# Second cross-attention of a two-layer fp32 kernel: DVE's reciprocals last in a slot, and four pieces of the layer's tail one slot later

## The chip, the cores and the metric

The kernel runs on one core of a Trainium2 chip. The metric is the device time of one execution in microseconds (us), the median of several runs. Engines are named as the profile names them: PE (TensorE matmul; PEld its weight loads), DVE (VectorE), ACT (ScalarE), POOL (GpSimd), SP (SyncE, which here only issues transfers).

## What is computed

The reference runs two layers over an input of 4 batches of 512 tokens with 128 features. Each layer is a cross-attention to a context and then a mixture of experts, both added to the input. The change touches the attention of the second layer alone:

```python
def _L1_xattn_ref(x, y, Wq, bq, Wk, bk, Wv, bv, W1, b1, W2, b2):
    q = (x @ Wq + bq).reshape(B, N, NUM_HEADS, HEAD_DIM)      # 16 heads of 8
    k = (y @ Wk + bk).reshape(B, M, NUM_HEADS, HEAD_DIM)      # M = 154
    v = (y @ Wv + bv).reshape(B, M, NUM_HEADS, HEAD_DIM)
    scores = jnp.einsum('bnhd,bmhd->bhnm', q, k) * scale
    attn = jax.nn.softmax(scores, axis=-1)
    out = jnp.einsum('bhnm,bmhd->bnhd', attn, v).reshape(B, N, IMAGE_DIM)
    h = jax.nn.relu(out @ W1 + b1)
    return h @ W2 + b2
...
x = x + _L1_xattn_ref(_layernorm(x), ctx_768, ...)
x = x + _L1_ffn_ref(_layernorm(x), ...)                       # gate: logits = x @ gate_weight.T
```

## The kernel before

Five programs, one for each engine, are written out by hand and meet through semaphores; no scheduler reorders them. The second attention (`attention1_pool`, `attention1_scalar`, `attention1_vector`, `attention1_tensor`) goes through the four batches (called chunks in the code), and in each through 16 heads as 4 groups `g` of 4 heads `i`. One head is a **slot** `(g, i)`. Batch 0 and batch 3 are written out; batches 1 and 2 are one hardware loop. `post` is 1 where a batch stands before this one, whose tail is then worked off in this one's slots, and `nxt` is 1 where one follows, whose queries and keys are made ahead.

What a slot does on each engine:

- **PE**: `score` of the next head (4 products into one of two pairs of PSUM banks; its halves wait for the exponentials of the head two before), at `i == 0` `mix` of the group two before (5 products with the values, L1918 and L1920; waits for the copies of all that group's turned heads), `turn_head` of the same head one group back (4 transposes, L1908, into one of two banks; after the fourth head also the group's `rests`), then the **events** of the slot from the table `layer1_slots`.
- **DVE**: `scan` (two maxima over the scores, L1750), `recip` of the head before (L1755; waits until ACT has ended that head's exponentials), `turn_out` (the copy of a turned head from PSUM, L1761; at the end of a group also of `rests`), then its part of the events of the slot before.
- **ACT**: 4 exponentials with their sums (L1671), and after the second one its part of the events of the slot before.
- **POOL**: `norm_head`, which multiplies a head's probabilities by the reciprocals (L1544 and L1545); in slots (1, 1) to (2, 0) of a batch with a next one, ahead of it, `spread_keys` (L1537, the keys of the batch after); in slot (2, 1), ahead of it, `rstd` (L523).

The events all go through one PSUM bank, `work1`, one after the other: each one's product on PE waits until DVE or ACT has emptied the bank from the one before (`work1_free`). Those of the tail of the batch before are W1a, W1b and W2 (the two layers behind the attention; DVE's part of W2 adds it to `x_tok`, and takes mean and variance of the rows, L696 to L701), XN (the turn of the normalised rows `xn_out`, L1873, which ACT and DVE split into `xt_bhi` and `xt_blo`), LT (the gate product, L491 to L493 with `gate_hi`, `gate_lo`; DVE copies it to `gate_rows`, L1739, and POOL keeps 8 rows of it by `keep_logits`, L1551) and LTT (its turn, L1878, L1743). Q0 to Q3 are the queries of the next batch (PE L491 to L493 with `xt_a`, ACT L1620, DVE L1722), K0, K1 its keys, V and VR this batch's values.

The normalised rows come about in three steps: DVE's part of W2 ends with `rstd_out` = variance + eps (L701) in slot (2, 0); POOL raises it to the power -0.5 in place (`rstd`, L523); DVE's `out_second` (L708, four of them) waits for that and writes `xn_out`.

A slot of DVE in `attention1_vector` reads:

```python
scan(b, g, i)
if i:
    recip(b, g, i - 1)
elif begun:
    recip(b, g - 1, GH - 1)
for args in turns:
    turn_out(*args)
for event in waiting:
    use(event, b, uses, before)
...
if post and (g, i) == (2, 1):
    out_second(b - 1, b + 3 * BATCH)
```

Of the kernel before, what the change touches and what calls it, by code (L numbers as in the profile page):

```python
# [137 lines left out]
def layer1_slots(post, nxt):  # L138

    return {
        (0, 0): ["Q3"], (0, 1): ["K0"] * nxt, (0, 2): ["K1"] * nxt, (0, 3): [],
        (1, 0): ["V", "VR"], (1, 1): ["W1a"] * post, (1, 2): ["W1b"] * post, (1, 3): ["W2"] * post,
        (2, 0): [], (2, 1): [], (2, 2): ["XN"] * post, (2, 3): ["LT"] * post,
        (3, 0): ["Q0"] * nxt, (3, 1): ["Q1"] * nxt, (3, 2): ["Q2"] * nxt, (3, 3): ["LTT"] * post,
    }


# [9 lines left out]
def program(nc, a, out):  # L160
# [8 lines left out]
    with stack:  # L169
# [272 lines left out]
        def chunks(eng, body):  # L442

            body(0, 0, 1)
            with eng.Fori(1, BATCH - 1) as b:
                body(b, 1, 1)
            body(BATCH - 1, 1, 0)
# [32 lines left out]
        def settled(eng):  # L480

            eng.wait_ge(x_loaded, 16)
# [37 lines left out]
        def rstd(pool, n, r):  # L520

            pool.wait_ge(var_ready, n)
            nc.gpsimd.tensor_tensor(r[:], r[:], minus_half[:], ALU.pow).then_inc(rstd_ready, 1)  # L523
# [970 lines left out]
        def uses1_before(b):  # L1494

            if isinstance(b, int) and b == 0:
                return n_first
            if isinstance(b, int) and b == BATCH:
                return n_first + n_one + n_each * (BATCH - 2) + n_last
            return (b - 1) * n_each + (n_first + n_one)  # L1500
# [3 lines left out]
        def key_slot(b, ahead=0):  # L1504

            if isinstance(b, int):
                return (b + ahead + 2) % 3
            return b if ahead else b - 1
# [17 lines left out]
        def attention1_pool(pool):  # L1526
            def split_keys(n, hi_ready):

                pool.wait_ge(hi_ready, n)
                nc.gpsimd.tensor_tensor(kq[:], kf[:], khi[:].bitcast(F32), ALU.subtract).then_inc(kq_ready, 1)  # L1530

            def spread_keys(b, i, n, ahead=0):

                settled(pool)
                pool.wait_ge(kq_ready, n)
                dst = keys1[:, bass.ds(key_slot(b, ahead), 1), GH * i:GH * i + GH, :].rearrange("p a h j -> p (a h) j")
                last = nc.gpsimd.tensor_tensor(dst, kq[:, i, :].bitcast(F32).unsqueeze(1).to_broadcast([P, GH, CTX]),  # L1537
                                               head_mask[:].unsqueeze(2).to_broadcast([P, GH, CTX]), ALU.mult)
                last.then_inc(keys_ready, 1)

            def norm_head(b, g, i):
                pool.wait_ge(recip1_ready, 16 * b + (4 * g + i + 1))
                rows, r = probs1[g % 2][:, i, :, :], rden[g % 2][:, i, :].unsqueeze(2)
                nc.gpsimd.tensor_tensor(rests1[g % 2][:, :, i, 0:REM], rows[:, :, MAIN:CTX], r.to_broadcast([P, NT, REM]), ALU.mult)  # L1544
                nc.gpsimd.tensor_tensor(rows[:, :, 0:MAIN], rows[:, :, 0:MAIN], r.to_broadcast([P, NT, MAIN]), ALU.mult)\  # L1545
                    .then_inc(probs1_normed, 1)

            def keep_logits(b, ready):
                settled(pool)
                pool.wait_ge(work1_free, ready)  # L1550
                nc.gpsimd.tensor_copy(logits_t[:, bass.ds(b, 1), :].rearrange("p a n -> p (a n)"), gate_rows[0:E1, :])\  # L1551
                    .then_inc(logits_kept, 1)

            def first():

                pool.wait_ge(l1_loaded, L1_LOADS)
                split_keys(1, khi_ready)
                for i in range(QUADS):
                    spread_keys(0, i, 1)
                pool.wait_ge(y_out, BATCH)  # L1560
                for n in range(2):
                    nc.gpsimd.memset(rests1[n][:, :, :, REM:RPAD], 0.0).then_inc(l1_const, 1)
                nc.gpsimd.memset(v1_main[:], 0.0).then_inc(l1_const, 1)
                nc.gpsimd.memset(v1_rem[:], 0.0).then_inc(l1_const, 1)

                nc.gpsimd.tensor_copy(ctx_cur[:], ctx_all[:, 0, 0:C_KEY]).then_inc(ctx_ready, 1)

            def body(b, post, nxt):
                if post:
                    settled(pool)  # L1570
                    pool.wait_ge(work1_free, uses1_before(b))
                    nc.gpsimd.tensor_copy(ctx_cur[:], ctx_all[:, bass.ds(b, 1), 0:C_KEY].rearrange("p a n -> p (a n)"))\
                        .then_inc(ctx_ready, 1)
                for g in range(GROUPS):
                    for i in range(GH):
                        step = GH * g + i
                        if nxt and step == 4:
                            pool.wait_ge(keys_ready, QUADS * b + QUADS)
                            split_keys(b + 2, khi_ready)
                        if nxt and 5 <= step < 5 + QUADS:  # L1580
                            spread_keys(b, step - 5, b + 2, ahead=1)
                        if post and (g, i) == (2, 1):
                            rstd(pool, b + 3 * BATCH, rstd_out)
                        if post and (g, i) == (3, 1):
                            keep_logits(b - 1, uses1_before(b) + USES1[post, nxt]["LT"])
                        norm_head(b, g, i)
                        if not post:
                            xa_ends[0]((g, i))

            xa_ends = []  # L1590

            def main(xa_end):
                xa_ends.append(xa_end)
                chunks(pool, body)

            def end(event):
                if event == "rstd":
                    rstd(pool, 4 * BATCH, rstd_out)
                else:
                    keep_logits(BATCH - 1, uses1_before(BATCH) + END_USES1["LT"])  # L1600
            return first, main, end
# [103 lines left out]
        def attention1_vector(dve):  # L1705
# [40 lines left out]
            def scan(b, g, i):  # L1746
                for half in range(2):
                    t = slice(2 * half, 2 * half + 2)
                    dve.wait_ge(scores1_ready, 32 * b + (8 * g + 2 * i + half + 1))
                    nc.vector.tensor_reduce(neg_max[g % 2][:, i, t], scores[i % 2][:, t, 0:CTX], AX.X, ALU.max, negate=True)\  # L1750
                        .then_inc(scores1_scanned, 1)
# [5 lines left out]
            def turn_out(b, g, i):  # L1757
                u = 5 * (g % 4) + i
                dve.wait_ge(turned1, 20 * b + (5 * g + i + 1))
                dst = probs1_t[:, i, :] if i < GH else probs1_rt[:]  # L1760
                nc.vector.tensor_copy(dst, turn[u % 2]).then_inc(turned1_out, 1)  # L1761
# [5 lines left out]
            def body(b, post, nxt):  # L1767
                begins = isinstance(b, int) and b == 0
                slots, uses, before = layer1_slots(post, nxt), USES1[post, nxt], uses1_before(b)
                vec.begin(base[0] if begins else base[0] + (b - 1) * LN_MARKS)  # L1770
                waiting, turns = [], []
                for g in range(GROUPS):
                    for i in range(GH):
                        begun = not (begins and g == 0)
                        scan(b, g, i)
                        if i:
                            recip(b, g, i - 1)
                        elif begun:
                            recip(b, g - 1, GH - 1)
                        for args in turns:  # L1780
                            turn_out(*args)
                        for event in waiting:
                            use(event, b, uses, before)
                        waiting = slots[g, i]
                        turns = [(b, g - 1, i)] * begun + [(b, g - 1, GH)] * (begun and i == GH - 1)
                        if post and (g, i) == (2, 1):
                            out_second(b - 1, b + 3 * BATCH)
                        if not post:
                            xa_ends[0]((g, i))
# [4 lines that stand above are left out]
# [688 lines left out]
```

## Time and profile before

| | us |
|---|---|
| runs of the kernel before | 878.06, 874.02, 878.06 (median 878.06) |
| the profiled execution | 878.74 |
| its span, first to last instruction | 876.1 |
| busy in the span: PE, DVE, ACT, POOL | 785.7, 596.7, 542.3, 449.7 |
| second attention, first to last exponential | 455.5 to 635.7 |
| batches 0 to 3 in it, by their first scan on DVE | 454.92, 495.62, 545.45, 593.67 |

The profile is of one execution. A line of its timeline has the start in us from the span's start, the duration, the engine, the line of the program, the operation, what it writes and reads, how many such instructions were merged, and in brackets how long the engine had been idle just before and which instruction's end released it. The durations of PE are modelled, those of POOL are rough; distances from start to start are firmer.

### The profile page before, as it was taken

Reading aid. Unit: us, or ns where it says so; the run is one execution under the profiler, and the core shown is the slowest. Engines: PE = TensorE matmul, PEld = TensorE weight load, DVE = VectorE, ACT = ScalarE, POOL = GpSimd, SP = SyncE. Lnnn points to the kernel's source line nnn. Section 1 sums busy time; section 2 is a strip of 40 time slices with the busy share of each in tenths; the row PEclk is TensorE's granted clock in tenths of the full one; section 3 lists DMA queues with packets and bytes.
Section 4 is the critical chain, followed back from the end, with each engine's and each line's share of the span. In section 5 each row is a group of like instructions: output and inputs, shape, how many; then the busy total and the mean of one; then the engine's idle time right before and its main releaser. Section 6 shows DMA issues by size and latency. Waiting matters only on the chain.

```text
span 876.1 us, 14259 instructions
## 1 busy us (share of the span) xinstructions
PE 785.7 (90%) x4105; PEld 586.7 (67%) x4105; DVE 596.7 (68%) x1455; ACT 542.3 (62%) x1665; POOL 449.7 (51%) x554
## 2 busy tenths in 40 slices
PE   8899999999998987999978788888877789999997
PEld 6776676676676766777766555655545566878785
DVE  2566757758473765776856757677747985868785
ACT  1366656656653654555568666757556666878785
POOL 1335443534333864666678574755544433645462
PEclk9879999999999998999987998989899998999999
DMA  9400000300000242323600000000000011212120
GB/s 210 183 1 1 1 1 1 98 1 3 1 1 1 98 120 89 120 96 120 244 20 1 1 1 1 0 0 1 1 1 0 1 50 51 73 55 83 35 68 25
DMA packets 18779, 40.72 MB, mean 46 GB/s; under 512 B 2656, under 2 KB 9056, under 8 KB 18336
## 3 DMA queue, kind: packets, MB, share of 16 engines
q1 hardware_dynamic: 16688, 36.81, 12.9%
q10 hardware_dynamic: 2032, 3.20, 1.5%
q8 instruction: 28, 0.46, 0.2%
q14 instruction: 31, 0.25, 0.1%
HBM read 38.76 MB, written 1.25 MB: 46 GB/s over the span
## 4 chain that ended last, share of the span: by engine, by line
PE 49%; DVE 17%; POOL 13%; issue 12%; ACT 6%; DMA 1%; POOLq 1%; SPq 0%; DVEq 0%; ACTq 0%
POOL h_lo L1384 7%; PE psum L491 6%; PE psum L492 5%; PE psum L493 5%; PE psum L1029 3%; PE psum L1056 3%; PE psum L1027 3%; PE psum L2075 3%; PE psum L2076 3%; POOL probs L1545 3%; PE psum L2077 3%; PE psum L1109 2%; PE psum L1035 2%; ACT probs L1671 2%; DVE below L2272 1%
## 5 line engine op out<-in xcount | busy, mean ns | idle before, releaser
L1671 ACT ACTIVATE probs<-psum,neg_max 128x154 f32<-128x154 f32 x256 | 96.8, 404 | 41.8 <-DVE neg_max L1750 41.7
L1384 POOL TENSOR_TENSOR h_lo<-h,h_hi 128x512 fp32r<-128x512 f32 x68 | 87.8, 1292 | 51.8 <-ACT h_hi L1327 51.5
L671 ACT ACTIVATE probs<-psum,neg_max 128x150 f32<-128x150 f32 x256 | 94.9, 392 | 14.9 <-DVE neg_max L785 14.8
L2213 POOL TENSOR_TENSOR h_lo<-h,h_hi 128x512 fp32r<-128x512 f32 x48 | 63.7, 1327 | 72.1 <-ACT h_hi L2164 72.1
L2306 DVE TENSOR_TENSOR h<-psum,shares 128x512 f32<-128x512 f32 x96 | 65.5, 688 | 28.7 <-ACT psum L2154 26.5
L542 POOL TENSOR_TENSOR rests<-probs,rden 128x88 f32<-128x88 f32 x64 | 21.4, 334 | 101.0 <-DVE rden L813 100.8
L2154 ACT ACTIVATE psum<-psum,b_cols 128x512 f32<-128x512 f32 x96 | 63.3, 660 | 14.9 <-PE psum L493 12.7
L819 DVE COPY probs_t<-psum 128x512 f32<-128x512 f32 x64 | 43.3, 678 | 35.1 <-PE psum L1109 35.0
L1545 POOL TENSOR_TENSOR probs<-probs,rden 128x512 f32<-128x512 f32 x64 | 66.6, 1041 | 0.0
L544 POOL TENSOR_TENSOR probs<-probs,rden 128x512 f32<-128x512 f32 x64 | 66.6, 1041 | 0.0
L2164 ACT ACTIVATE h_hi<-h 128x512 fp32r<-128x512 f32 x96 | 59.8, 624 | 6.4 <-DVE h L2306 6.3
L1349 ACT ACTIVATE psum<-psum 128x512 f32<-128x512 f32 x64 | 37.2, 581 | 42.6 <-PE psum L493 42.1
L1452 DVE TENSOR_TENSOR gated<-psum,shares 128x512 f32<-128x512 f32 x64 | 44.0, 688 | 25.3 <-ACT psum L1349 24.9
L491 PE MATMUL psum<-xt_bhi,w_both 128*128 (+1 forms) x136 | 56.8, 418 | 4.9 <-ACT psum L1349 3.1
L1750 DVE TENSOR_REDUCE neg_max<-psum 128x2 f32<-128x308 f32 x128 | 54.9, 471 | 7.0 <-PE psum L1895 6.7
L785 DVE TENSOR_REDUCE neg_max<-psum 128x2 f32<-128x300 f32 x128 | 54.3, 462 | 7.7 <-PE psum L493 6.4
L1544 POOL TENSOR_TENSOR rests<-probs,rden 128x104 f32<-128x104 f32 x64 | 23.1, 360 | 70.3 <-DVE rden L1755 69.8
L1327 ACT ACTIVATE h_hi<-h 128x512 fp32r<-128x512 f32 x68 | 42.6, 626 | 25.4 <-DVE h L1457 20.2
L1895 PE MATMUL psum<-keys,q 128*128 128x154 f32 (+1 forms) x256 | 51.1, 323 | 7.1 <-ACT probs L1671 5.2
L1761 DVE COPY probs_t<-psum 128x512 f32<-128x512 f32 x64 | 42.9, 675 | 20.5 <-PE psum L1908 20.4
L1671 ACT ACTIVATION_READ_ACCUMULATOR probs<-psum,neg_max 128x1 f32 x256 | 56.6, 221 | 0.0
L492 PE MATMUL psum<-xt_blo,w_both 128*128 (+1 forms) x136 | 54.8, 403 | 0.0
(260 smaller groups left out, 2315.9 us busy)
## 6 DMA issues: line engine op xcount, KB each, us to landing
shares<-share_dram SPq DMA_DIRECT2D x32, 512.0 KB, 3.7
shares<-share_dram SPq DMA_DIRECT2D x24, 256.0 KB, 3.4
raw<-in_w SPq DMA_DIRECT2D x2, 2048.0 KB, 11.3
raw<-in_w SPq DMA_DIRECT2D x1, 3264.0 KB, 13.2
share_first<-share_dram SPq DMA_DIRECT2D x8, 256.0 KB, 3.2
x_tok<-in_x SPq DMA_DIRECT2D x4, 256.0 KB, 15.6
out<-x_tok SPq DMA_DIRECT2D x4, 256.0 KB, 3.1
wq_t<-in_wq_t ACTq DMA_DIRECT2D x1, 512.0 KB, 4.0
```

What stands on the lines that cost most here:

```text
L491: nc.tensor.matmul(dst, w[0], x[0], start=True, stop=False)
L492: nc.tensor.matmul(dst, w[0], x[1], start=False, stop=False)
L544: nc.gpsimd.tensor_tensor(rows[:, :, 0:MAIN], rows[:, :, 0:MAIN], r.to_broadcast([P, NT, MAIN]), ALU.mult)\
L671: last = nc.scalar.activation(probs[g % 2][:, head, t, :], scores0[t][:, h, :], ACT.Exp, bias=neg_max[g % 2][:, head, t:t + 1], accum_out= ...
L1384: nc.gpsimd.tensor_tensor(h0_lo[e % SPLITS][:], h0[e % 2][:], h0_hi[e % SPLITS][:].bitcast(F32), ALU.subtract)\
L1545: nc.gpsimd.tensor_tensor(rows[:, :, 0:MAIN], rows[:, :, 0:MAIN], r.to_broadcast([P, NT, MAIN]), ALU.mult)\
L1671: last = nc.scalar.activation(probs1[g % 2][:, i, t, :], scores[i % 2][:, t, 0:CTX], ACT.Exp, bias=neg_max[g % 2][:, i, t:t + 1], accum_ou ...
L1750: nc.vector.tensor_reduce(neg_max[g % 2][:, i, t], scores[i % 2][:, t, 0:CTX], AX.X, ALU.max, negate=True)\
L2154: nc.scalar.activation(dst, up1[u % 4], ACT.Gelu_apprx_tanh, bias=b1_cols[:, u:u + 1]).then_inc(gelu_done, 1)
L2164: nc.scalar.activation(h1_hi[u % 4][:], src[:], ACT.Copy).then_inc(h1_hi_done, 1)
L2213: engine.tensor_tensor(h1_lo[u % 4][:], src[u % 4][:], h1_hi[u % 4][:].bitcast(F32), ALU.subtract)\
L2306: nc.vector.tensor_tensor(h1[u % 4][:], act1_held[u % 2], shares1[:, e % RING1, :], ALU.mult).then_inc(h1_done, 1)
```

## The change

Two orders are changed, and nothing that is computed.

On DVE a slot's `recip` now stands last, behind the copies of turned heads and behind the slot's events. And of the tail of the batch before, four pieces move: `out_second` from slot (2, 1) to (2, 2), XN from (2, 2) to (2, 3), LT from (2, 3) to (3, 0), there behind Q0 where there is a next batch, and POOL's `keep_logits` from (3, 1) to (3, 2). POOL's `rstd` stays in slot (2, 1).

```diff
-        (2, 0): [], (2, 1): [], (2, 2): ["XN"] * post, (2, 3): ["LT"] * post,
-        (3, 0): ["Q0"] * nxt, (3, 1): ["Q1"] * nxt, (3, 2): ["Q2"] * nxt, (3, 3): ["LTT"] * post,
+        (2, 0): [], (2, 1): [], (2, 2): [], (2, 3): ["XN"] * post,
+        (3, 0): ["Q0"] * nxt + ["LT"] * post, (3, 1): ["Q1"] * nxt, (3, 2): ["Q2"] * nxt, (3, 3): ["LTT"] * post,
...
-                        if post and (g, i) == (3, 1):
+                        if post and (g, i) == (3, 2):
                             keep_logits(b - 1, uses1_before(b) + USES1[post, nxt]["LT"])
...
                         scan(b, g, i)
+                        for args in turns:
+                            turn_out(*args)
+                        for event in waiting:
+                            use(event, b, uses, before)
                         if i:
                             recip(b, g, i - 1)
                         elif begun:
                             recip(b, g - 1, GH - 1)
-                        for args in turns:
-                            turn_out(*args)
-                        for event in waiting:
-                            use(event, b, uses, before)
                         waiting = slots[g, i]
                         turns = [(b, g - 1, i)] * begun + [(b, g - 1, GH)] * (begun and i == GH - 1)
-                        if post and (g, i) == (2, 1):
+                        if post and (g, i) == (2, 2):
                             out_second(b - 1, b + 3 * BATCH)
```

DVE in batch 3, from the end of its part of W2 in slot (2, 0) to the normalised rows; the loop of batches 1 and 2 has the same order with register instructions between:

```order
 L701 TENSOR_SCALAR rstd_out<-moments 128x4
-L1750 TENSOR_REDUCE neg_max<-psum 128x2 x2
-L1755 RECIPROCAL rden<-den 128x4
-L1761 COPY probs_t<-psum 128x512
+L1755 RECIPROCAL rden<-den 128x4
+L1750 TENSOR_REDUCE neg_max<-psum 128x2 x2
+L1761 COPY probs_t<-psum 128x512
+L1755 RECIPROCAL rden<-den 128x4
+L1750 TENSOR_REDUCE neg_max<-psum 128x2 x2
+L1761 COPY probs_t<-psum 128x512
+L1755 RECIPROCAL rden<-den 128x4
 L708 TENSOR_SCALAR xn_out<-x_tok,moments,rstd_out 128x128 x4
```

The first reciprocal with a plus is that of head (1, 3), which stood ahead of W2 before; between `rstd_out` and `xn_out` there are now two scans and two copies instead of one of each.

PE in the loop of batches 1 and 2, at the end of group 2 (slot (2, 3)), where `rests` of the group before are turned:

```order
 L1908 MATMUL psum<-ident,rests_1 128x128 x4
 L1845 REGISTER_ALU
-L491 ISA
-L491 MATMUL psum<-xt_bhi,gate_hi 128x512
-L492 REGISTER_ALU
-L492 MATMUL psum<-xt_blo,gate_hi 128x512
-L493 MATMUL psum<-xt_bhi,gate_lo 128x512
+L1873 MATMUL psum<-ident,xn_out 128x128 x4
 L1894 REGISTER_ALU
 L1895 ISA
```

The turn XN takes the place of the gate product LT, ahead of the scores of head (3, 1) (L1895).

PE in the same loop, in slot (3, 0), behind the query product Q0:

```order
 L492 MATMUL psum<-xt_a_lo,wq_hi 128x512
 L493 MATMUL psum<-xt_a_hi,wq_lo 128x512
+L1845 REGISTER_ALU
+L491 ISA
+L491 MATMUL psum<-xt_bhi,gate_hi 128x512
+L492 REGISTER_ALU
+L492 MATMUL psum<-xt_blo,gate_hi 128x512
+L493 MATMUL psum<-xt_bhi,gate_lo 128x512
 L1894 REGISTER_ALU
 L1895 ISA
```

LT, which needs `work1` emptied of Q0, now stands ahead of the scores of head (3, 2). POOL's order changes only in `keep_logits`; SP's not at all.

## Rows read from the trace of the kernel before

**Rows 1.** Busy time by stage, all of the second attention but its last heads; columns after the length: PE, PEld, DVE, ACT, POOL busy (instructions), granted clock, DMA
```profile
455.00:640.00 185.00, 150.22 (x904) 106.22 (x903) 131.57 (x341) 125.52 (x577) 114.74 (x158) 0.89 0.00 1
```
**Rows 2.** Who waited for whom, 455 to 642 us: total, times, longest
```profile
DVE xn_out L708 <- POOL rstd_out L523: 5.7, 3, 1.9
```
**Rows 3.** Timeline of DVE, batch 2, slots (0, 3) to (1, 0)
```profile
553.61 0.18 DVE L1755 RECIPROCAL rden<-den 128x4 f32<-128x4 f32 x1 [0.28 <-ACT probs L1671]
...
555.65 0.18 DVE L1755 RECIPROCAL rden<-den 128x4 f32<-128x4 f32 x1 [0.48 <-ACT probs L1671]
...
556.35 0.68 DVE L1761 COPY probs_rt<-psum 128x512 f32<-128x512 f32 x1
```
**Rows 4.** Timeline of PE, the mix in slot (1, 0) of batches 1 and 2
```profile
506.74 1.90 PE L1918 MATMUL psum<-probs_t,v_main 128*32 128x512 f32 x8 [0.97 <-DVE probs_rt L1761]
...
508.56 1.95 PE L1920 MATMUL psum<-probs_rt,v_rem 128*128 128x512 f32 x2
...
557.09 1.06 PE L1918 MATMUL psum<-probs_t,v_main 128*32 128x512 f32 x8 [0.97 <-DVE probs_rt L1761]
```
**Rows 5.** Timeline of DVE, batch 2, slots (2, 0) to (2, 3)
```profile
567.20 0.18 DVE L1755 RECIPROCAL rden<-den 128x4 f32<-128x4 f32 x1 [0.50 <-ACT probs L1671]
...
571.01 0.86 DVE L1750 TENSOR_REDUCE neg_max<-psum 128x2 f32<-128x308 f32 x2
571.79 0.17 DVE L1755 RECIPROCAL rden<-den 128x4 f32<-128x4 f32 x1
571.88 0.66 DVE L1761 COPY probs_t<-psum 128x512 f32<-128x512 f32 x1
574.40 1.12 DVE L708 TENSOR_SCALAR xn_out<-x_tok,moments,rstd_out 128x128 f32 x4 [1.86 <-POOL rstd_out L523]
575.43 0.85 DVE L1750 TENSOR_REDUCE neg_max<-psum 128x2 f32<-128x308 f32 x2
...
576.87 0.85 DVE L1750 TENSOR_REDUCE neg_max<-psum 128x2 f32<-128x308 f32 x2
```
**Rows 6.** Timeline of POOL in the same stretch
```profile
569.64 1.21 POOL L1537 TENSOR_TENSOR keys<-kq,head_mask 128x616 f32 x1
572.04 0.36 POOL L1544 TENSOR_TENSOR rests<-probs,rden 128x104 f32<-128x104 f32 x1 [1.19 <-DVE rden L1755]
...
573.35 1.01 POOL L523 TENSOR_TENSOR rstd_out<-rstd_out,minus_half 128x4 f32<-128x4 f32 x1
```
**Rows 7.** Timeline of PE in the same stretch: the turn XN
```profile
575.64 1.11 PE L1873 MATMUL psum<-ident,xn_out 128*128 128x128 f32 x4 [1.58 <-DVE xn_out L708]
```
**Rows 8.** Busy time by stretch behind XN's wait, batches 2 and 1 (columns as in Rows 1)
```profile
575.60:581.90 6.30, 6.09 (x23) 5.11 (x23) 5.78 (x15) 5.15 (x25) 4.08 (x6) 0.50 0.00 0
...
527.40:534.10 6.70, 6.32 (x26) 4.78 (x28) 6.17 (x16) 5.13 (x26) 4.08 (x6) 0.50 0.01 2
```
**Rows 9.** Timeline of all engines, batch 2, slots (3, 0) to (3, 2)
```profile
581.54 0.68 DVE L1739 COPY gate_rows<-psum 128x512 f32<-128x512 f32 x1
582.04 1.06 PE L1918 MATMUL psum<-probs_t,v_main 128*32 128x512 f32 x8
...
584.35 0.48 PE L491 MATMUL psum<-xt_a_hi,wq_hi 128*128 x1
...
585.33 0.69 ACT L1620 ACTIVATE q<-psum,cols 128x512 fp32r<-128x512 f32 x1 [1.84 <-PE psum L493]
...
586.05 0.76 DVE L1722 SCALAR_TENSOR_TENSOR q<-psum,cols,q 64x512 fp32r<-64x512 f32 x1 [0.72 <-ACT q L1620]
...
586.84 0.86 DVE L1750 TENSOR_REDUCE neg_max<-psum 128x2 f32<-128x308 f32 x2
```
**Rows 10.** Timeline of PE, the mix in slot (3, 0) of batch 3
```profile
628.66 1.56 PE L1918 MATMUL psum<-probs_t,v_main 128*32 128x512 f32 x8
```
**Rows 11.** Timeline of PE: the turn of `rests`, batches 1 and 2, in slots (0, 3) and (2, 3)
```profile
504.10 0.66 PE L1908 MATMUL psum<-ident,rests 128*128 128x128 f32 x4
...
578.94 1.06 PE L1908 MATMUL psum<-ident,rests 128*128 128x128 f32 x4
```

## The prediction

> **What bounds it now.** I read the busy time by stage first, to see whether an engine is full in the second attention. None is: of 185 us PE has 150, DVE 132, ACT 126, POOL 115, at a mean clock of 0.89 [rows 1]. So the stage is a chain that passes from engine to engine, and what ends each wait counts. The list of waits gives the one that the change aims at: DVE idles 5.7 us in three waits for POOL's `rstd`, once in each of batches 1 to 3 [rows 2]. Then I read the timelines of the stretches whose order changes; times below are batch 2's unless another is named.
>
> In slot (1, 0) DVE waits 0.48 us for ACT ahead of its reciprocal, 0.28 in the slot before, and the copy of `rests` that opens the mix comes behind both [rows 3]. The mix itself starts when that copy ends [rows 4]. In slot (2, 1) the row to see is `xn_out` at 574.40, released by POOL after 1.86 us [rows 5]; POOL had begun head (2, 0) only when DVE's reciprocal at 571.79 was out, and `rstd` stands behind it [rows 6]. PE waits 1.58 us for XN behind `xn_out` [rows 7], and behind that wait the granted clock stands at 0.50, half of 2.4 GHz, for 6.3 to 6.7 us; batch 3 shows the same [rows 8].
>
> **The parts and their prices.** A minus is time gained.
>
> *Reciprocals behind the copies, slots (0, 2) to (1, 0) of batches 1 and 2.* ACT is full there (keys K0 and K1 beside the exponentials), so its end stays. But the copies no longer stand behind 0.28 + 0.48 us of waiting and one reciprocal [rows 3]: the copy of `rests` ends, and the mix starts, 0.8 earlier. ACT's next exponentials, the values and W1a to W2 all hang on that mix: -0.8 twice. Batch 1's mix was also slow, 1.90 and 1.95 for its two products against 1.06, with the clock falling in it after a 0.97 wait [rows 4]. That wait shrinks; whether the slow mix (1.7) goes with it the rows don't tell, as batch 2 had the same wait and no fall. Bounds 0 and -1.7; I take half, -0.85.
>
> *The reciprocal of head (1, 3)* is the one that hurts. It stood at 567.20, ahead of W2 [rows 5]; now it stands behind W2's whole part on DVE, just ahead of the scan at 571.01. POOL runs in order and has behind it: head (1, 3), 1.31 (start to start of the rows at 572.04 and 573.35), the last `spread_keys` 1.21, head (2, 0) 1.31, `rstd` 1.01 [rows 6], plus about 0.25 from a reciprocal to POOL's start: 5.1 us. So `xn_out` starts 5.1 after that scan's time, at 576.1 instead of 574.40, before the 0.8 of above. DVE has by then done a second scan, copy and reciprocal, 1.44 from scan to scan [rows 5]. The scan of slot (2, 3) is thus 1.7 - 1.44 = 0.3 later: +0.3 twice. The wait that the change covers comes back in these two batches, at about its old length. Batch 3 has no keys to spread, and head (1, 3) hides behind the scan; there only the copy of 0.6 comes ahead of the reciprocal of (2, 0): `xn_out` 0.6 later, 1.44 done ahead, -0.8.
>
> *XN and LT one slot later.* From the scan of (2, 3) at 576.87 to the mix in (3, 0) at 582.04 are 5.2 us now [rows 5, 9], with XN, its split, LT and the copy of the gate rows in between. Without LT and its copy, at full clock, I count 3.6: two scans of 0.77 with two copies of 0.58, then the copy of `rests` 0.6 and a reciprocal, start to start. The mix is 1.6 earlier: -1.6 in each batch. In batches 1 and 2 that is given back. LT needs `work1` emptied of Q0, which DVE does at 586.81 [rows 9], and PE holds the scores of (3, 2) behind LT, DVE its scan. Added between Q0's DVE part and that scan: LT, 0.98 like Q0's product (584.35 to 585.33), a release of 0.05, the copy 0.6, a reciprocal 0.09: +1.7 [rows 9]. In batch 3 there is no Q0 and the copy of the turned head runs beside LT: +1.1. Its mix also began at half clock, 1.56 for 1.06 [rows 10]: -0.5.
>
> *`keep_logits`* on POOL goes one slot later; POOL is busy 115 of 185 us [rows 1], and only the second mixture reads those rows, so it is costed at nothing. No transfer moves, and SP's queue is as before.
>
> Up to here: batches 1 and 2, -0.8 + 0.3 - 1.6 + 1.7 = -0.4 each; batch 3, -0.8 - 1.6 + 1.1 - 0.5 = -1.8; batch 1's mix -0.85. Together -3.4.
>
> *Reciprocals that now cost.* In the query slots and behind each mix DVE waits anyway, and the reciprocal stood inside that wait for nothing. Behind the event it delays the next scan by 0.09, from its start at 571.79 to that of the copy at 571.88 [rows 5]. Behind the mixes the copy ahead of the mix gains the same 0.09; in some eight query slots nothing returns it: +0.7. The Trainium skill, page "VectorE: DVE Perf Modes", section "The DRAIN you can't avoid", says that the next operation does not start until the pipe has emptied. By that each reciprocal would cost its whole 0.17 [rows 5], 1.4 in all, and the time would be 881.7; the rows show the copy starting before the reciprocal's end, so I keep 0.09.
>
> *PE's clock.* This decides the sign. PE's wait for XN goes, but a longer one takes its place. From the scan of (2, 1) at 571.01 to the end of PE's work that follows from it, 574.06 (575.64 less the 1.58 idle [rows 7]), are 3.05 us. The scan of (2, 2) now comes at about 571.8, so PE is out of work at 574.85. Its next turn, that of `rests`, needs the copy behind the scan of (2, 3), which waits for `xn_out`: 576.4, plus 0.77 and 0.6, 577.8. PE idles about 3 us in batches 1 and 2, and by the same count 2 us in batch 3, where now it is 1.58. After all three of the present waits, the clock fell [rows 8]. What stands behind the wait now is the turn of `rests` (1.06 for 0.66 at half clock [rows 11]), XN and the scores at a like loss, and the mix (3.8 for 2.1 [rows 4]): 2.8 at most if all of it runs at half clock, nothing if the clock holds. As the clock came back within 6.7 us [rows 8], and these four take about that long at the low level, I take 1.7 for batches 1 and 2 and 1.4 for batch 3: +4.8. The Trainium skill, page "Perfetto Trace Analysis", section "Matmul Optimizations", says that the matmul engine scales its power by its use, so matmuls should come back to back in batches. By that rule the change costs what this term says, and without it the time would be 875.4; the trace agrees with the rule, with 0.50 behind each of the three waits.
>
> *PE's new wait for Q0.* From the end of Q0's product to the end of DVE's part, 585.3 to 586.8, PE now stands still 1.5 us ahead of LT [rows 9]. That is near XN's 1.58, and a fall there would slow Q1 and Q2 by 0.75 each (0.98 in the ratio 1.90 to 1.06): bounds 0 and 1.5, in two batches. Dense work stands on both sides, so I take a quarter, +0.4 twice.
>
> **Sum.** -3.4 + 0.7 + 4.8 + 0.8 = +2.9, say 3. The profiled execution took 878.74, so one like it would take 881.7. It lies 0.7 above the median of 878.06; my time for the median is 881.0.
>
> **Rivals.**
>
> 1. *The clock holds* behind the longer wait and the one for Q0. For it: waits of 0.97 pass both ways [rows 4]. Against it: three of three at 1.58 [rows 7, 8]. Without 4.8 and 0.8: 875.4.
> 2. *`rstd` comes early and the clock holds.* If POOL's queue behind head (1, 3) is not what ends the wait, `xn_out` starts 1.05 earlier in batches 1 and 2: 875.4 - 2.1 = 873.3. Against it: POOL runs in order, and its rows leave no gap to do this in.
> 3. *Slower: the low clock lasts* through the whole of the mix in all three batches and returns at the wait for Q0. Its place is slots (2, 3) to (3, 2), its point PE idle for 3 us instead of 1.58. All four pieces at half clock add 1.1, 1.1 and 1.4, the query products 1.1 in each of two batches: 881.0 + 5.8 = 886.8.
> 4. *The change moves only work that nobody waits for*, and just the 0.7 of reciprocals shows: 878.8. Against it: the waits of rows 3, 5 and 7 lie on DVE's and PE's way.
>
> **How the numbers follow.** A measurement of this kernel can tell about 0.5%, 4.4 us, from no change: 873.7 to 882.5. The forecast has a chance of 0.50, spread by its clock terms over 877 to 884.5: 0.36 within the bound, 0.14 slower. Rival 1 has 0.17, of which 0.05 fall under 873.7 by batch 1's mix; rival 2 has 0.08, faster; rival 3 has 0.17, slower; rival 4 has 0.08, the same. Faster 0.13, same 0.56, slower 0.31. The range 875 to 886 leaves out rival 2, the lower part of rival 1 and half of rival 3, about 0.2.
>
> **What would show it.** Right: DVE's wait for `rstd` still some 2 us in batches 1 and 2, and 1 in batch 3; POOL's head (1, 3) starting behind `rstd_out`'s row; the mix of slot (1, 0) 0.8 earlier after its batch's first scan; PE idle 2 to 3 us ahead of the turn of `rests` in slot (2, 3), then a clock of 0.50 into the mix; the product with `gate_hi` 1.5 us behind Q0's. Wrong: `xn_out` without a wait, a clock at 1.00 from slot (2, 1) to (3, 2), or ACT idle in slots (0, 2) to (1, 0).

## The result, and the profile of the changed kernel

| | before | changed |
|---|---|---|
| median (lowest to highest) of 9 runs each, us | 876.79 (873.45 to 879.94) | 882.54 (880.33 to 884.70) |
| ratio of the times, 95% interval | | 1.0074 [1.0055, 1.0094] |
| the profiled execution, its own time, us | 878.74 | 883.15 |
| its span, us | 876.1 | 880.5 |
| second attention by batch, us: 0, 1, 2, 3 | 40.70, 49.83, 48.22, 48.61 | 42.48, 49.70, 51.41, 49.48 |

The changed kernel is slower by 0.74%, some 6.5 us (the medians differ by 5.75 us); the prediction said 3 us. The last row of the table runs from the first scan of a batch on DVE to that of the next, and in batch 3 to the last copy of `rests`: +1.78, -0.13, +3.19 and +0.87, together +5.7 us. The stage begins 2.4 us earlier in the profile after, and what follows it is 1.1 us longer; the change touches neither.

The list of waits, from 455 to 648 us (total, times, longest), stands against [rows 2]:

```profile
PE psum L1908 <- DVE probs_t L1761: 13.1, 10, 3.8
...
DVE xn_out L708 <- POOL rstd_out L523: 5.2, 3, 2.1
...
DVE gate_rows L1739 <- PE psum L493: 2.3, 2, 1.1
...
DVE rden L1755 <- ACT probs L1671: 1.2, 2, 1.0
```

The wait for `rstd` is still there, 5.2 for 5.7 us. DVE's wait for ACT ahead of the reciprocals has gone from 9.7 to 1.2 us. New among PE's longest waits are those of up to 3.8 us for a copied head.

DVE in batch 2, from the reciprocal of head (1, 3) to the scan of slot (2, 3); it answers to [rows 5]:

```profile
570.82 0.17 DVE L1755 RECIPROCAL rden<-den 128x4 f32<-128x4 f32 x1
570.90 0.83 DVE L1750 TENSOR_REDUCE neg_max<-psum 128x2 f32<-128x308 f32 x2
571.65 0.68 DVE L1761 COPY probs_t<-psum 128x512 f32<-128x512 f32 x1
...
573.68 0.16 DVE L1755 RECIPROCAL rden<-den 128x4 f32<-128x4 f32 x1
575.91 1.89 DVE L708 TENSOR_SCALAR xn_out<-x_tok,moments,rstd_out 128x128 f32 x4 [2.07 <-POOL rstd_out L523]
577.72 0.85 DVE L1750 TENSOR_REDUCE neg_max<-psum 128x2 f32<-128x308 f32 x2
```

POOL in the same stretch, against [rows 6]:

```profile
571.07 0.36 POOL L1544 TENSOR_TENSOR rests<-probs,rden 128x104 f32<-128x104 f32 x1 [2.86 <-DVE rden L1755]
...
572.38 1.22 POOL L1537 TENSOR_TENSOR keys<-kq,head_mask 128x616 f32 x1
573.56 0.36 POOL L1544 TENSOR_TENSOR rests<-probs,rden 128x104 f32<-128x104 f32 x1
...
574.87 1.01 POOL L523 TENSOR_TENSOR rstd_out<-rstd_out,minus_half 128x4 f32<-128x4 f32 x1
575.85 0.36 POOL L1544 TENSOR_TENSOR rests<-probs,rden 128x104 f32<-128x104 f32 x1
576.16 1.04 POOL L1545 TENSOR_TENSOR probs<-probs,rden 128x512 f32<-128x512 f32 x1
```

Two things are to be seen. POOL's queue (head (1, 3), keys, head (2, 0), `rstd`) runs without a gap from 571.07, and `xn_out` starts 5.01 us after the scan of slot (2, 1). And `xn_out` takes 1.89 us where it took 1.12: this time POOL has a reciprocal left, and starts head (2, 1) at 575.85, beside it. It is so in all four batches (1.87, 1.89, 1.89, 1.84). One instruction of the four carries it; here it is alone:

```profile
576.21 1.08 DVE L708 TENSOR_SCALAR xn_out<-x_tok,moments,rstd_out 128x128 f32 x1
```

It starts 0.05 us behind POOL's `probs` row of 576.16, and ends 0.09 us after that row's end at 577.20; alone such an instruction takes 0.34 us. The kernel before had such a row already, outside the second attention: the same four instructions for the last batch take 3.15 us, beside two of POOL's that take 1.26 us each and start at 656.42 and 657.70:

```profile
656.41 3.15 DVE L708 TENSOR_SCALAR xn_out<-x_tok,moments,rstd_out 128x128 f32<-128x128 f32 x4 [0.97 <-POOL rstd_out L523]
```

PE in batch 2, from slot (2, 2) to the product with `gate_hi`, against [rows 7, 9, 11]:

```profile
574.80 0.61 PE L1908 MATMUL psum<-ident,probs 128*128 128x128 f32 x4
579.23 1.12 PE L1908 MATMUL psum<-ident,rests 128*128 128x128 f32 x4 [3.81 <-DVE probs_t L1761]
580.13 1.06 PE L1873 MATMUL psum<-ident,xn_out 128*128 128x128 f32 x4
580.85 1.12 PE L1895 MATMUL psum<-keys,q 128*128 x4
581.89 1.33 PE L1918 MATMUL psum<-probs_t,v_main 128*32 128x512 f32 x8
...
587.07 0.49 PE L491 MATMUL psum<-xt_bhi,gate_hi 128*128 x1 [1.66 <-DVE q L1722]
```

Stretches with their granted clock (columns as in [rows 1]), in order of time: behind that wait in batch 1, the first mix of batch 2, behind that wait in batch 2, from the mix over the wait for Q0 in batch 2, and behind that wait in batch 3:

```profile
524.50:530.50 6.00, 2.89 (x16) 2.73 (x20) 5.13 (x13) 3.13 (x15) 2.45 (x4) 0.50 0.01 3
...
545.00:548.00 3.00, 3.00 (x12) 0.89 (x11) 1.38 (x5) 2.34 (x12) 1.67 (x3) 0.50 0.00 0
...
579.00:582.00 3.00, 2.77 (x16) 2.64 (x20) 2.19 (x6) 2.23 (x11) 1.36 (x2) 0.51 0.00 0
582.50:592.00 9.50, 6.83 (x41) 4.47 (x34) 5.87 (x14) 4.62 (x20) 2.85 (x5) 1.00 0.00 0
627.00:633.50 6.50, 6.15 (x22) 3.46 (x23) 3.85 (x10) 4.61 (x23) 2.71 (x4) 0.50 0.01 3
```

The clock stands at half behind PE's long wait in all three batches, at 1.00 over the wait for Q0, and at half once more in batch 2's first mix.

### The profile page after: what moved, and what is told of

Its sections match the earlier page's. It is cut to its first block, busy times and chain, and to the rows that moved or that the text cites. A ratio compares the mean times of both kernels' runs of the same rounds, so it can differ in the third digit from the quotient of the medians.

```text
span 880.5 us, 14259 instructions
## 1 busy us (share of the span) xinstructions
PE 783.1 (89%) x4105; PEld 585.4 (66%) x4105; DVE 599.7 (68%) x1455; ACT 542.8 (62%) x1665; POOL 449.8 (51%) x554
## 4 chain that ended last, share of the span: by engine, by line
PE 51%; DVE 17%; POOL 13%; issue 11%; ACT 6%; DMA 1%; POOLq 1%; SPq 0%; DVEq 0%; ACTq 0%
POOL h_lo L1384 6%; PE psum L491 6%; PE psum L493 6%; PE psum L492 5%; PE psum L1029 3%; PE psum L1056 3%; PE psum L1027 3%; PE psum L2075 3%; PE psum L2077 3%; POOL probs L1545 3%; PE psum L2076 3%; PE psum L1109 3%; ACT probs L1671 2%; PE psum L1035 2%; DVE xn_out L708 1%
## 5 line engine op out<-in xcount | busy, mean ns | idle before, releaser
L1895 PE MATMUL psum<-keys,q 128*128 128x154 f32 (+1 forms) x256 | 50.5, 319 | 7.9 <-ACT probs L1671 6.3
L491 PE MATMUL psum<-xt_bhi,w1s_hi 128*128 (+1 forms) x128 | 53.7, 420 | 1.3 <-ACT psum L2154 1.3
```

The lines of the kernel that those rows point to most:

```text
L491: nc.tensor.matmul(dst, w[0], x[0], start=True, stop=False)
```

## The experiments

The profile gave a theory: three things cost time that the prediction had at nothing or too low. (a) `xn_out` is slowed by a head that POOL runs beside it. (b) POOL's queue, held back by the late reciprocal of head (1, 3), keeps the wait for `rstd`. (c) A reciprocal behind DVE's part of a query product costs more than 0.09 us. The rivals were that `xn_out` is slow for its place and not for POOL, and that the moved XN and LT, with PE's clock, are the whole loss. Ratios below are to the kernel before, run on the same chip.

**One half of the change at a time.** The reciprocals last in a slot, behind `turn_out` and the event, with the tail (xn_out, XN, LT, logits) where it was:

```diff
 scan(b, g, i)
-if i:
-    recip(b, g, i - 1)
-elif begun:
-    recip(b, g - 1, GH - 1)
...
+if i:
+    recip(b, g, i - 1)
+elif begun:
+    recip(b, g - 1, GH - 1)
```

> Only the reciprocals go last in a slot; XN, LT, the normalised output and the logits stay in their old slots. Theory (the normalised output takes 1.87 us instead of 1.12 us where POOL normalises a head at the same time): in batches 1 to 3 POOL has no reciprocal left to start a head with behind rstd, so xn_out takes 1.12 us there, and 1.87 us in batch 0, where the reciprocal now stands just ahead of it. DVE waits 3.6 us for rstd in batches 1 and 2, as POOL's queue behind head (1, 3) still ends it; PE waits about 3.3 us for XN. Sum against the kernel before: mixes -1.6, the slow mix of batch 1 -1.7 to 0, xn_out later 1.7 + 1.7 + 0.6, batch 0 +1.8, query slots +1.2: +3.7, about 880.5 us. Rival (a reciprocal just ahead of xn_out is what slows it, whatever POOL does): 1.87 us in all four batches, 882.7 us. Second rival (the reciprocals cost nothing and the whole loss is PE's clock behind the moved XN): 876 us or less.

Measured: 881.23 against 874.67 us, ratio 1.0067 [1.0042, 1.0093]: 5.9 us, where the sum had 3.7. That sum counted 1.7 us for the slow mix of batch 1 [rows 4] as won. But in the four runs below that keep the reciprocals ahead of it in their old place, this mix comes behind the same wait of 0.97 us and its first product takes 1.06 or 1.07 us: the slow one does not come in every execution, and the sum should not have counted it as won. And the tail alone, which is the change without the piece of diff above:

> Only xn_out, XN, LT and the logits go one slot later; the reciprocals stay where they were, so POOL's rstd is early. Theory: xn_out waits only 0.5 us for rstd; in batches 1 to 3 POOL has the reciprocal of head (2, 1) by then, runs that head beside xn_out, and xn_out takes 1.87 us; in batch 0 it takes 1.11 us. From the scan of slot (2, 1) to that of (2, 3) 5.2 us instead of 5.9, from there to the scan of (3, 2) 1.1 us longer in each of three batches, as in the changed kernel; PE still idles about 2.7 us ahead of the turn of rests and its clock falls. About +1.2 us, 878 us. Rival (a reciprocal just ahead of xn_out slows it): there a copy stands ahead of it, so 1.12 us everywhere, 875.8 us. Second rival (the loss is in the clock behind the moved XN alone): about +4.4 us, 881 us.

Measured: 876.95 against 874.67 us, ratio 1.0008 [0.9987, 1.0029]. `xn_out` in batches 0 and 2 of the first, then in batches 0 and 2 of the second run (DVE's timeline):

```profile
458.09 1.87 DVE L708 TENSOR_SCALAR xn_out<-x_tok,moments,rstd_out 128x128 f32<-128x128 f32 x4
...
574.73 1.12 DVE L708 TENSOR_SCALAR xn_out<-x_tok,moments,rstd_out 128x128 f32 x4 [3.50 <-POOL rstd_out L523]
```

```profile
456.34 1.12 DVE L708 TENSOR_SCALAR xn_out<-x_tok,moments,rstd_out 128x128 f32<-128x128 f32 x4
...
571.72 1.89 DVE L708 TENSOR_SCALAR xn_out<-x_tok,moments,rstd_out 128x128 f32 x4 [0.43 <-POOL rstd_out L523]
```

In the first run a reciprocal is the instruction ahead of `xn_out` in all four batches (in batches 1 to 3 with the wait for `rstd` between), but only in batch 0 does POOL have a head to run beside it (its rows start at 458.25). In the second a copy stands ahead of it in batches 1 to 3, and it takes 1.84 to 1.90 us there, with POOL's head at 571.66 beside it. So it is POOL, and the rival of the reciprocal's place falls. The wait for `rstd` is 3.5 us in the first and 0.43 us in the second: the late reciprocal makes it. The two ratios add up to that of the whole change, within their intervals, and nearly all of the loss is the reciprocals'.

**The place of the reciprocal within a slot.** The changed kernel with the reciprocal behind the copies but ahead of the slot's event:

> The changed kernel, with the reciprocal behind the copies of turned heads but ahead of the slot's event (values, W1, W2, query products). Theory: the reciprocal of head (1, 3) comes ahead of W2's part, POOL reaches rstd 0.9 us earlier, so xn_out starts 4.1 us instead of 5.0 behind the scan of (2, 1) in batches 1 and 2; the query slots lose their 0.2 us; in batch 0 POOL is done with its head before xn_out, which takes 1.11 us there and still 1.87 us in batches 1 to 3. -1.8 - 0.8 - 1.3 against the changed kernel: about 878.6 us. Rival (the place of the reciprocal within a slot does not matter; all of the loss lies in the moved XN and LT): as the changed kernel, 882.5 us.

Measured: 879.14 us, ratio 1.0026 [1.0004, 1.0049], as the theory had it. DVE waits 1.02 us for `rstd` in batch 1, 1.00 in batch 2, and `xn_out` takes 1.12 us in batch 0 and 1.84 to 1.89 us in the others.

**Nothing for POOL to do beside `xn_out`.** The changed kernel with the two calls of slot (2, 2) exchanged:

```diff
+if post and (g, i) == (2, 2):
+    out_second(b - 1, b + 3 * BATCH)
 if i:
     recip(b, g, i - 1)
...
-if post and (g, i) == (2, 2):
-    out_second(b - 1, b + 3 * BATCH)
```

> The changed kernel, with the reciprocal of head (2, 1) behind the normalised output in slot (2, 2) of batches 1 to 3, batch 0 left as it is. Theory: POOL then has nothing to do beside xn_out in batches 1 to 3, and it takes 1.12 us there, while in batch 0 it stays at 1.87 us; DVE's next scans come 0.75 us earlier three times: about 880.3 us. Rival (xn_out is slow for where its rows lie or for its slot, whatever POOL does): 1.87 us in all batches and 882.5 us. Second rival (PE's clock takes the gain back, since the wait ahead of the turn of rests only gets shorter by 0.75 us): xn_out takes 1.12 us but the time stays at 882.5 us.

Measured: 880.77 us, ratio 1.0057 [1.0040, 1.0074]. `xn_out` takes 1.12, 1.11 and 1.12 us in batches 1 to 3, and 1.87 us in batch 0, which was left as it was. The ratio of the changed kernel falls by 0.0017, 1.5 us, where three times 0.75 is 2.25: the interval allows both. The profile of this run has part of the second rival too: the mixes of slot (3, 0) lose 1.0, 1.7 and 1.5 us to the low clock, 4.2 together, where the changed kernel's lose 0.5, 0.3 and 1.8, together 2.6.

**The tail alone with the same exchange.**

> The tail alone (reciprocals in their old place), with the reciprocal of head (2, 1) behind the normalised output in slot (2, 2) of batches 1 to 3. Theory: xn_out takes 1.12 us instead of 1.87 us, and the time falls by 1.5 to 2.2 us against the tail alone (the changed kernel gained 1.5 us by this): ratio to the kernel before 0.9985; what is left is the tail's own worth, the covered wait for rstd against LT behind Q0 and the clock. Rival (PE's idle time ahead of the turn of rests drops the clock as before and takes the gain back): xn_out 1.12 us long, ratio 1.001.

Measured: 874.94 against 876.24 us, ratio 0.9994 [0.9966, 1.0023]; 1.12 us three times. The tail in its new place, undisturbed, is worth nothing that can be measured.

**POOL's `rstd` earlier.** In the changed kernel, one line:

```diff
-if post and (g, i) == (2, 1):
+if post and (g, i) == (2, 0):
     rstd(pool, b + 3 * BATCH, rstd_out)
```

> The changed kernel, with POOL's rstd ahead of head (2, 0). Theory (POOL's queue behind head (1, 3) ends the wait for rstd): xn_out starts 1.26 us earlier in batches 1 and 2 (3.75 us behind the scan of (2, 1) instead of 5.0) and about 1.1 us earlier in batch 3, without a wait there; it still takes 1.87 us, as head (2, 0) or (2, 1) runs beside it; -3.6 us against the changed kernel, ratio to the kernel before 1.003. Rival (POOL's queue does not end it): xn_out 5.0 us behind that scan, ratio 1.007.

Measured: 884.36 us, ratio 1.0094 [1.0058, 1.0129]: the theory's time is missed. POOL, then DVE, in batch 2 of this run:

```profile
574.40 1.01 POOL L523 TENSOR_TENSOR rstd_out<-rstd_out,minus_half 128x4 f32<-128x4 f32 x1
575.37 0.36 POOL L1544 TENSOR_TENSOR rests<-probs,rden 128x104 f32<-128x104 f32 x1
575.69 1.04 POOL L1545 TENSOR_TENSOR probs<-probs,rden 128x512 f32<-128x512 f32 x1
576.69 0.36 POOL L1544 TENSOR_TENSOR rests<-probs,rden 128x104 f32<-128x104 f32 x1
577.00 1.04 POOL L1545 TENSOR_TENSOR probs<-probs,rden 128x512 f32<-128x512 f32 x1
```

```profile
575.44 2.69 DVE L708 TENSOR_SCALAR xn_out<-x_tok,moments,rstd_out 128x128 f32 x4 [0.75 <-POOL rstd_out L523]
```

`xn_out` comes 3.7 us behind the scan of (2, 1), as expected, so POOL's queue did end the wait. But now two heads run beside it, and it takes 2.69 us: no head 1.12, one 1.89, two 2.69. The next scan gains only 0.5 us, PE still stands 3.3 us in batches 1 and 2, and the clock is at half for 6.8 us in each of the three batches, where the changed kernel's profile had 6.8, 3.4 and 6.8.

The same line in the kernel before, where POOL idles ahead of that head [rows 6]:

> The kernel before, with POOL's rstd ahead of head (2, 0) instead of behind it, all else as before. Theory: POOL idles 1.19 us ahead of that head, so rstd costs it about 0.2 us, and xn_out no longer waits (1.86 us in each of three batches); but head (2, 0) then runs beside xn_out, which takes 1.87 instead of 1.12 us. The scan of (2, 2) comes 1.1 us earlier three times, PE's wait ahead of XN shrinks from 1.6 to about 0.4 us: -3.3 us if the clock still falls, up to -7 us if it holds; ratio 0.992 to 0.996. Rival (the wait for rstd is not on the path that sets the end, as ACT or PE would end the next wait anyway): no change, ratio 1.000.

Measured: 873.14 against 876.24 us, ratio 0.9973 [0.9945, 1.0001], less than the 0.992 to 0.996 that was expected, though the interval allows them. The wait of 5.7 us is gone, and `xn_out` takes 1.82 to 1.92 us in batches 1 to 3, with head (2, 0) beside it. With the reciprocal of head (2, 0) moved behind `xn_out` as well:

> As the run above, and the reciprocal of head (2, 0) behind the normalised output in slot (2, 1) of batches 1 to 3, so that POOL does not run a head beside it. Theory: xn_out without a wait and 1.12 us long, the scan of (2, 2) 1.9 us earlier than before in three batches: -5.6 us, up to -9 us where the clock holds too; ratio 0.990 to 0.994. Rival (POOL's later head (2, 0) becomes the next wait, since it starts 1.8 us later than before): no better than the run above. Second rival (xn_out is slow without POOL too): 1.87 us long.

Measured: 869.09 against 876.24 us, ratio 0.9920 [0.9893, 0.9948]. `xn_out` has no wait and takes 1.11 us in batches 1 to 3. POOL's later head delays nobody that shows: the stage is shorter in each of these batches.

**The query slots alone.** The changed kernel, with the reciprocal ahead of the event only where this is a query product:

> The changed kernel, with the reciprocal ahead of the event only where the event is a query product (13 slots), else last as in the change. Theory: the reciprocal is in a ring of scan, exponentials, ACT's query, DVE's query, and costs 0.21 us in each slot: from query to query 2.76 us instead of 2.97 us, 12 to 13 x 0.21 = -2.6 us, and in batch 0 POOL is done with its head before xn_out, which takes 1.12 instead of 1.87 us: -3.3 us in all against the changed kernel, ratio to the kernel before 1.0037. Rival (my forecast's price, 0.09 us in some eight slots): -0.7 - 0.75 us, ratio 1.006.

Measured: 879.54 against 874.90 us, ratio 1.0051 [1.0030, 1.0072]. This lies between the two times, and the interval allows both; the pitch, the time from one query to the next, decides. `xn_out` in batch 0 takes 1.12 us, as expected. DVE in batch 2 of the changed kernel, then of the run with the reciprocal ahead of every event:

```profile
590.83 0.76 DVE L1722 SCALAR_TENSOR_TENSOR q<-psum,cols,q 64x512 fp32r<-64x512 f32 x1 [0.52 <-ACT q L1620]
591.62 0.18 DVE L1755 RECIPROCAL rden<-den 128x4 f32<-128x4 f32 x1
591.83 0.86 DVE L1750 TENSOR_REDUCE neg_max<-psum 128x2 f32<-128x308 f32 x2
...
593.80 0.76 DVE L1722 SCALAR_TENSOR_TENSOR q<-psum,cols,q 64x512 fp32r<-64x512 f32 x1 [0.52 <-ACT q L1620]
```

```profile
587.22 0.76 DVE L1722 SCALAR_TENSOR_TENSOR q<-psum,cols,q 64x512 fp32r<-64x512 f32 x1 [0.30 <-ACT q L1620]
588.00 0.86 DVE L1750 TENSOR_REDUCE neg_max<-psum 128x2 f32<-128x308 f32 x2
...
589.50 0.18 DVE L1755 RECIPROCAL rden<-den 128x4 f32<-128x4 f32 x1
589.98 0.76 DVE L1722 SCALAR_TENSOR_TENSOR q<-psum,cols,q 64x512 fp32r<-64x512 f32 x1 [0.30 <-ACT q L1620]
```

From query to query it is 2.97 us with the reciprocal behind and 2.76 ahead, as in the query slots alone here. The scan starts 0.21 us behind the reciprocal, not 0.09, and DVE waits 0.52 us for ACT instead of 0.30: ACT's query stands behind the exponentials, and these behind the scan, so the 0.21 goes round from slot to slot.

**All remedies together.** In the kernel before: `rstd` ahead of head (2, 0), that head's reciprocal behind `xn_out`, and the others behind the copies but ahead of the slot's event:

> The kernel before, with rstd ahead of head (2, 0) on POOL, the reciprocal of head (2, 0) behind the normalised output, and all other reciprocals behind the copies of turned heads but ahead of the slot's event. Theory: on top of what the early rstd with the late reciprocal gave (ratio 0.992), the copies of slots (0, 2) to (2, 0) no longer wait for ACT: from the copy of rests in (0, 0) to that in (2, 0) 21.4 us instead of 23.2 us in batches 1 and 2, 20.8 instead of 21.6 us in batch 3: -4.5 us; some 0.5 us twice is lost as the reciprocal of (1, 3), and with it POOL's queue and rstd, comes later: ratio 0.988. Rival (the lost time at rstd is as in the changed kernel, 2 us in batches 1 and 2): 0.992.

Measured: 865.40 against 874.90 us, ratio 0.9879 [0.9849, 0.9910]. The loss of 0.5 us that was expected at POOL isn't there: POOL was still spreading keys when the reciprocal of (1, 3) came out. DVE's waits for ACT are gone and the copy of `rests` in (2, 0) comes earlier, but 0.7 us of that is given back at once: behind that copy DVE waits 0.88 us for PE's product W2, where it waits 0.20 us with the reciprocals ahead of the copies. DVE in batch 2 of this run:

```profile
562.20 0.68 DVE L1761 COPY probs_t<-psum 128x512 f32<-128x512 f32 x1
562.80 1.11 DVE L708 TENSOR_SCALAR xn_out<-x_tok,moments,rstd_out 128x128 f32 x4
563.82 0.17 DVE L1755 RECIPROCAL rden<-den 128x4 f32<-128x4 f32 x1
```

No wait stands ahead of `xn_out`, and its reciprocal follows it. The granted clock of the same run from 474 to 640 us (columns as in [rows 1]):

```profile
474.00:640.00 166.00, 136.18 (x878) 93.12 (x876) 121.97 (x319) 114.46 (x501) 102.14 (x139) 1.00 0.00 1
```

It is 1.00 throughout. With the reciprocal of (1, 3) left ahead of the copies:

> As the run above, but the reciprocal of head (1, 3) in slot (2, 0) stays ahead of the copies, so that POOL's queue is as early as in the kernel before. Theory: xn_out without a wait, and the gain of the late reciprocals only in slots (0, 2) to (1, 3): -3.5 us on the ratio of 0.992, so 0.988. Rival (all of the gain of the slots (1, 0) to (2, 0) came from that one reciprocal): 0.990.

Measured: 865.56 us, ratio 0.9873 [0.9843, 0.9903], no different. And the first of the two with the changed kernel's tail, and the reciprocals of heads (2, 0) and (2, 1) both behind `xn_out`:

> The changed kernel's tail (xn_out, XN, LT and the logits one slot later) with all remedies: rstd ahead of head (2, 0), the reciprocals of heads (2, 0) and (2, 1) behind xn_out, all other reciprocals behind the copies but ahead of the event. Theory: with no wait for rstd left to cover, moving the tail gains nothing at xn_out, and LT behind Q0 costs 2 to 2.5 us in each of batches 1 and 2: 4 us slower than the like kernel with the tail in its old place, ratio 0.9925. Rival (the tail's new place is sound, and only the slow xn_out and the reciprocals spoilt it): as the like kernel, 0.988 or less.

Measured: 867.41 us, ratio 0.9893 [0.9865, 0.9921]. My 4 us are missed. From the copy of `rests` in (2, 0) over that in (3, 0) to that of the next batch's (0, 0), this run has 10.66 + 13.37 and 10.56 + 13.96 us in batches 1 and 2, the one before the last 11.88 + 11.66 and 11.79 + 11.68; in batch 3 it is 0.5 us shorter. The tail's move takes 1.7 and 2.3 us behind Q0 and gives 1.2 us ahead of the mix. Of the 2.3 us some 0.6 are the clock, which fell behind the wait for Q0 in batch 2 (0.52 from 578.4 to 581.8 us).

## Why the prediction was right in its sign and half its size

By its own steps:

- **Reciprocals behind the copies: right.** The mix of slot (1, 0) comes 10.29 us after its batch's first scan for 11.12 in batch 1, 0.83 earlier for the 0.8 forecast. Batch 1's slow mix went whole, 1.7 us for the half that was taken; but the same fall came in batch 2's first mix, with 1.93 us for its first product, and cost 1.4. So 0.3 came of it for 0.85. That either is due to the change is not shown: four runs with these reciprocals in their old place have no slow mix in slot (1, 0) of batch 1.
- **The reciprocal of head (1, 3) and POOL's queue: right.** 5.01 us for 5.1, waits of 2.02, 2.07 and 1.08 us for 2, 2 and 1. The reciprocals alone make the wait worse, and without their move the tail leaves 0.4 to 0.5 us of it, so the cause is shown.
- **`xn_out` at its old 1.12 us: the step that failed.** The working moved it to where POOL has a ready head and left its length alone. Four times 0.75 is 3.0 us, as much as the whole forecast. Batch 0, costed at a few reciprocals, lost 1.78 us, 0.75 of it so.
- **PE's wait ahead of the turn of `rests`: right in kind.** 3.82, 3.81 and 2.77 us for 3, 3 and 2; the 0.8 over is the longer `xn_out`. The clock fell behind all three. The mix started 4.17 us behind the scan of (2, 3), where I had counted 3.6 at full clock (the terms that I listed add up to 3.4); the run with all remedies and the tail moved, whose clock held there, has 3.51. With the mixes' own loss (0.5, 0.3 and 1.8 us) the clock's price is 4.2 us for 4.8, and 4.5 if 3.51 is what it is counted from. The first half of the third rival, a low clock through the whole mix, came in batch 3 alone.
- **LT behind Q0: right.** PE waits 1.66 us there for 1.5, and the exchange of -1.6 for +1.7 has its like in the pair of runs with the remedies, -1.2 for +1.7 where the clock held. The fall of the clock at that wait, priced 0.4 twice, did not come in this profile: 1.00 from the mix on. It can come: the other seven runs with the moved tail have 14 such waits of 1.66 us, and behind two of them the clock fell (batch 1 with the reciprocal behind the copies, 0.52 from 535.5 to 539.0 us, and batch 2 of the last run above).
- **Reciprocals that now cost: mis-sized.** 0.21 us in nearly each of 12 query slots (0.09 from Q2 to Q3 in batch 2, 6.35 us for 6.26), some 2.4 us in place of 0.7.

So +3.0 for `xn_out`, +1.7 for the reciprocals and +0.5 for the mixes were left out, and 0.6 and 0.8 too much was put down for the clock: 2.9 + 3.8 = 6.7 us, near the 6.5 us of the ratio and 1 us above the 5.7 us of the two profiles. The pieces are not independent, as the exchange shows that gave back 1.5 us and not 2.25. That the median came out only 1.5 us above the forecast is luck: the kernel before had a median 1.3 us below the 878.06 that the sum began from, and the change itself cost about twice what the sum had.

The rivals: the clock did not hold, `rstd` was not early, and somebody did wait. The clock stood at 0.50 behind each of the three waits. With the rule that the prediction took from the Trainium skill, page "Perfetto Trace Analysis", section "Matmul Optimizations", on products back to back, the trace agrees there; behind the waits of 1.66 us for Q0 the clock mostly stayed at 1.00.

For `xn_out` the Trainium skill has a rule that I did not apply: the page "SBUF — State Buffer", section "SBUF: two separate sides", says that VectorE and GpSimd share a pair of SBUF ports, which the one that starts first holds for its whole instruction while the other is blocked, if VectorE's is in a 2-port mode or has two SBUF inputs. The trace agrees: one instruction stretched from 0.34 to 1.08 us, to just behind the end of POOL's; the copies and scans from PSUM beside POOL's heads kept their 0.68 and 0.83 us. So did some that read and write SBUF alone: the reciprocal of 573.68 beside POOL's head takes 0.16 us, and in the kernel before the four statistics of L696 at 569.59 take 0.87 us beside POOL's keys of 569.64 [rows 6], as they do without. Which mode `xn_out` runs in no run here shows. For the scan behind the reciprocal, the page "VectorE: DVE Perf Modes", section "Two Vector instructions with no wait between them", gives as a model that an instruction whose operand begins in another quadrant of partitions (32 of them) than that memory's last one begins only when all earlier ones are finished. DVE's part of the query product uses partitions 64 to 127, and the trace agrees: 0.21 us behind it, 0.09 elsewhere. The whole reciprocal, 0.17 us, which the prediction gave as the other price, was thus nearer in these slots than the 0.09 that it kept.

## What to carry to other kernels

When an instruction is moved, ask what the other engines will be doing at its new place: `xn_out`, put where a result has also set POOL free, ran against POOL, and one of its instructions took as long as POOL's. Not every DVE instruction on SBUF does so, so look in the trace for a place where this one already stands beside POOL. An instruction with slack in one slot can stand in a ring in another; look for the pitch of the ring before pricing it. Here a wait was better taken away at its source than covered: POOL's idle time ahead of one head held all of `rstd`, and one line on POOL with one reciprocal moved was worth 0.8%, with the other reciprocals ahead of the events 1.2%, where moving the waiting part gave nothing.

## What was not expected of the hardware

- The stretch of `xn_out` goes by whole POOL instructions: 1.12, 1.89 and 2.69 us with no, one and two heads beside it, while POOL's own rows stay at 0.36 and 1.04 us.
- The same reciprocal costs the next scan 0.09 us behind a copy and 0.21 us behind DVE's part of a query product, which lies on partitions 64 to 127.
- With the waits for `rstd` and for XN gone, in the run with all remedies, the granted clock is 1.00 from 474 to 640 us; it was 0.93 over the same stretch before. Of the 12.0 us by which the stage, from its first scan to the last copy of `rests`, is shorter in that run (175.3 for 187.4 us), 5.7 are the wait for `rstd`, and 2.3 came with the reciprocals behind the copies (with the first two remedies alone the stage takes 177.7 us, and the clock is 1.00 there too). That the other 4 us are the clock, 1.7 of them the slow mix of batch 1, is argued, not shown by a run of its own. Why a mix falls to the low clock in one execution and not in another, in batch 1 before and in batch 2 of the changed kernel, stays open.
